# Attention with relative positions: high and low parts of the row and column logits interleaved in memory

**Profile.** The page is one execution under the profiler, slowest core; times in us unless marked ns, Lnnn a source line. Parts: engine busy times, 40 slices in busy tenths (PEclk is TensorE's granted clock), DMA queues, the critical chain, the costliest instruction groups (busy, mean ns, idle before and its releaser), DMA issues. The chain is left out here.

```text
span 2060.3 us, 29415 instructions; the slowest of 8 cores (2049.4 to 2060.3 us)
## 1 busy us (share of the span) xinstructions
PE 1911.6 (93%) x10734; PEld 1224.4 (59%) x10734; DVE 1491.8 (72%) x1789; ACT 770.4 (37%) x1471; POOL 231.1 (11%) x383
## 2 busy tenths in 40 slices
PE   2998989989928999999999999999999999999977
PEld 1877777889914545555555555555555554555657
DVE  5755655468827879888888887888888887665524
ACT  1444433100013434444444443444444444444431
POOL 0000000000011121212121211111111111111100
PEclk9999999999969999999999999999999999999988
DMA  5355566664275663534363535344353435332123
GB/s 175 126 158 144 144 158 172 196 134 93 70 156 125 154 126 90 144 98 105 94 161 79 128 87 130 101 119 99 97 136 93 101 86 151 100 95 57 35 56 106
DMA packets 191430, 241.01 MB, mean 117 GB/s; under 512 B 28435, under 2 KB 179575, under 8 KB 189063
## 3 DMA queue, kind: packets, MB, share of 16 engines
q1 hardware_dynamic: 161304, 197.33, 37.8%
q0 software_dynamic: 15104, 34.47, 6.7%
q10 hardware_dynamic: 14880, 7.35, 1.4%
HBM read 170.77 MB, written 68.27 MB: 116 GB/s over the span
## 5 line engine op out<-in xcount | busy, mean ns | idle before, releaser
L1417 ACT ACTIVATE attend_prob<-attend_s 128x480 f32<-128x480 f32 (+1 forms) x1080 | 540.9, 552 | 765.6 <-PE attend_s L1334 765.3
L1452 DVE TENSOR_REDUCE attend_part_max<-attend_guest 128x1 f32<-128x768 f32 x540 | 507.8, 954 | 163.2 <-PE attend_guest L1231 162.3
L1484 DVE TENSOR_TENSOR attend_prob_sum<-attend_prob_sum,attend_prob 128x960 f32<-128x960 f32 (+1 forms) x480 | 536.7, 1118 | 40.4 <-ACT attend_prob L1417 38.0
L1306 PE MATMUL attend_sum<-attend_prob,attend_v 128*64 128x480 f32 (+1 forms) x2160 | 538.5, 577 | 0.0
L1333 PE MATMUL attend_s<-attend_q_block,attend_k_block 128*128 128x480 f32 (+1 forms) x1080 | 418.0, 387 | 53.5 <-DMA attend_v<-v_scratch 32.3
L1334 PE MATMUL attend_s<-attend_q_block,attend_k_block 113*128 113x480 f32 (+1 forms) x1080 | 405.1, 375 | 0.0
L1231 PEld LDWEIGHTS attend_guest<-attend_ka,attend_qa 128*128 128x128 f32 x1080 | 169.4, 189 | 326.3 <-DVE attend_part_max L1452 207.3
L1231 PE MATMUL attend_guest<-attend_ka,attend_qa 128*128 128x384 f32 x1080 | 323.8, 381 | 0.0
L1333 PEld LDWEIGHTS attend_s<-attend_q_block,attend_k_block 128*128 128x128 f32 x1080 | 205.1, 190 | 149.6 <-issue 95.9
L1334 PEld LDWEIGHTS attend_s<-attend_q_block,attend_k_block 113*128 113x128 f32 x1080 | 206.2, 191 | 13.4
L1306 PEld LDWEIGHTS attend_sum<-attend_prob,attend_v 128*64 128x64 f32 x2160 | 109.1, 135 | 164.2 <-issue 128.4
(11 more groups left out here) (149 smaller groups left out, 1279.8 us busy)
## 6 DMA issues: line engine op xcount, KB each, us to landing
attend_q_block<-row_logits_scratch SPq DMA_DIRECT2D x720, 30.0 KB
attend_k_block<-k_split_scratch SPq DMA_DIRECT2D x108, 192.0 KB, 3.9
attend_q_block<-q_split_scratch SPq DMA_DIRECT2D x48, 360.0 KB
q_split_scratch<-prepare_qk_split SPq DMA_DIRECT2D x24, 480.0 KB, 3.7
k_split_scratch<-prepare_qk_split SPq DMA_DIRECT2D x48, 240.0 KB, 3.8
attend_q_block<-q_split_scratch SPq DMA_DIRECT2D x48, 240.0 KB
row_logits_scratch<-prepare_row_split SPq DMA_DIRECT2D x72, 144.0 KB, 3.1
column_logits_scratch<-prepare_column_split SPq DMA_DIRECT2D x12, 864.0 KB, 9.8
```

Of the source, the lines that this page charges most:

```text
L1306: mm = nc.tensor.matmul(psO[s * D:(s + 1) * D, 0:QN[c]], v[:, key_tile(t), s * D:(s + 1) * D], prob[:, (n * SLOTS + m) % NPB, s, 0:QN[c]], ...
L1417: nc.scalar.activation(prob[:, (n * SLOTS + m) % NPB, s, 0:QN[c]], psS[(2 * m + s) % NSB][:, 0:QN[c]], ACT.Exp).then_inc(exped, 1)
L1452: nc.vector.tensor_reduce(part_max[:, half, t, j:j + 1], psG[g][:, :, 0:HN], mybir.AxisListType.XY, ALU.max).then_inc(guest_read, 1)
L1484: nc.vector.tensor_tensor(sums, sums, prob[:, buf, :, 0:QN[c]], ALU.add).then_inc(added, 1)
```

**Starting point.**

| | value |
| --- | --- |
| median of the runs | 2063.21 us |
| profiled execution, its own time | 2062.99 us |
| its span, slowest core (range of the cores) | 2060.3 us (2049.4 to 2060.3) |
| TensorE matmul busy | 1911.6 us, 93% |
| VectorE busy | 1491.8 us, 72% |
| ScalarE busy | 770.4 us, 37% |
| sync engine's DMA queue q1 | 161304 packets, 197.33 MB, 37.8% of the 16 DMA engines |
| `attend`: matmuls of the scores | 597 to 1948 us of the span |

**Computes.**

```python
def layer0(x):            # x: 2 x 48 x 48 x 768, twelve heads of 64, S = 2304 tokens
    qkv = x.reshape(B, S, 768) @ qkv_w + qkv_b
    attn = einsum('bqc,bkc->bqk', q * scale, k)
    rel_h = einsum('bhwc,hkc->bhwk', r_q, Rh)      # row logits: 48 for each query
    rel_w = einsum('bhwc,wkc->bhwk', r_q, Rw)      # column logits: 48 for each query
    attn = attn + rel_h[..., :, None] + rel_w[..., None, :]
    return softmax(attn) @ v                       # then @ proj_w + proj_b
x = x + layer0(group_norm(x))
x = x + layer1(group_norm(x))   # rfft2, two small complex layers, irfft2
```

**Patch.** The two scratch tensors get another order of axes: row logits from (part, 48 rows) to (6 groups, part, 8 rows), column logits from (part, 48 columns) to (3 groups, part, 16 columns). The 8 high and 8 low rows that a key tile needs then follow each other, as do the 16 + 16 column rows. `load_rows` becomes one DMA of 16 rows where two of 8 were issued, and a chunk's queries are loaded in 8 DMAs where it took 12. The stores of `prepare` go the other way: one DMA for each part where one took both. The first load of `prepare`'s `qa` takes three DMAs for the row logits where it took one.

```diff
@@ scratch
-    relH = scratch("row_logits_scratch", (NP, 2, 2, H, S))
-    relW = scratch("column_logits_scratch", (NP, 2, 2, W, S))
+    relH = scratch("row_logits_scratch", (NP, 2, KI, 2, KR, S))
+    relW = scratch("column_logits_scratch", (NP, 2, KG, 2, KW, S))
@@ prepare, store_rel (and the same for w_hl)
                         for s in range(2):
-                            sp.dma_start(relH[o, s].rearrange("a r q -> r a q")[:, :, g * RQ * W:(g + 1) * RQ * W],
-                                         h_hl.bitcast(F32)[s * D:s * D + H, b]).then_inc(h_stored[b], 16)
+                            for part in range(2):
+                                sp.dma_start(relH[o, s, :, part, :, g * RQ * W:(g + 1) * RQ * W],
+                                             h_hl.bitcast(F32)[s * D:s * D + H, b, part]).then_inc(h_stored[b], 16)
@@ prepare, load_qa
-                    for dst, src in ((d[D:D + H], every_group(relH[0, s, 0, :, cols])),
-                                     (d[0:D], every_group(qHL[0, s * D:(s + 1) * D, 0, cols])),
-                                     (d[D + H:P], relW[0, s, 0].rearrange("(j k) q -> k j q", j=KG)[:, :, cols])):
+                    for j in range(KG):
+                        sp.dma_start(d[D:D + H, j], relH[0, s, :, 0, :, cols]).then_inc(qa_loaded[p % 2], 16)
+                    for dst, src in ((d[0:D], every_group(qHL[0, s * D:(s + 1) * D, 0, cols])),
+                                     (d[D + H:P], relW[0, s, :, 0].rearrange("j k q -> k j q")[:, :, cols])):
@@ attend
-        QL, KL = 12, 7
+        QL, KL = 8, 7
-        def load_rows(sp, n, c, i, j, part, done):
+        def load_rows(sp, n, c, i, j, done):
             cols = slice(Q0[c], Q0[c] + QN[c])
-            at = D + 2 * KW + part * KR
-            sp.dma_start(q1.bitcast(F32)[at:at + KR, :, j, cols], both(relH, n, part)[i * KR:(i + 1) * KR, :, cols]
-                         ).then_inc(done, 16)
+            sp.dma_start(q1.bitcast(F32)[D + 2 * KW:D + 2 * KW + 2 * KR, :, j, cols],
+                         relH[n, :, i].rearrange("s a k q -> (a k) s q")[:, :, cols]).then_inc(done, 16)
@@ attend, load_q (two steps of each where there were four)
+            elif step < 6:
+                src = relW[n, s].rearrange("j a k q -> (a k) j q")[:, :, cols]
+                dst = q1.bitcast(F32)[D:D + 2 * KW, s, :, cols]
             else:
+                src = every_group(relH[n, s, 0].rearrange("a k q -> (a k) q")[:, cols])
+                dst = q1.bitcast(F32)[D + 2 * KW:D + 2 * KW + 2 * KR, s, :, cols]
@@ attend, pair
                         if i + 1 < KI:
-                            for part in range(2):
-                                load_rows(sp, n, c, i + 1, j, part, rows_loaded[j])
+                            load_rows(sp, n, c, i + 1, j, rows_loaded[j])
```

More of the change, by code:

```diff
@@ L332, in prepare @@
         NREL_ALL = PAIRS * RGROUPS
-        QAL0 = 3
+        QAL0 = KG + 2
         HN = GK // 2
@@ L385, in load_wv @@
                         sp.wait_ge(rel_lo, 2 * NREL_ALL)
-                        sp.wait_ge(w_stored, PAIRS * 32)
+                        sp.wait_ge(w_stored, PAIRS * 64)
                         for i in range(NHB):
-                            sp.wait_ge(h_stored[i], PAIRS * RG // NHB * 32)
+                            sp.wait_ge(h_stored[i], PAIRS * RG // NHB * 64)
                         sp.wait_ge(lo_set, PRODUCT_AT[PAIRS, QC - 1] + 1)
@@ L416, in store_rel @@
                         for s in range(2):
-                            sp.dma_start(relW[o, s].rearrange("a r q -> r a q"), w_hl.bitcast(F32)[s * D:s * D + W]
-                                         ).then_inc(w_stored, 16)
+                            for part in range(2):
+                                sp.dma_start(relW[o, s, :, part], w_hl.bitcast(F32)[s * D:s * D + W, part]
+                                             ).then_inc(w_stored, 16)
                 for i in range(4):
@@ L631, in round_rel @@
                         if m >= NHB:
-                            act.wait_ge(h_stored[m % NHB], m // NHB * 32)
+                            act.wait_ge(h_stored[m % NHB], m // NHB * 64)
                     elif g == RG and o >= 1:
-                        act.wait_ge(w_stored, o * 32)
+                        act.wait_ge(w_stored, o * 64)
                     for s in range(2):
@@ L903, in attend @@
         a_view = aD[0:LAST].rearrange("o p q -> p o q")
-        def both(d, n, part):
-            return d[n, :, part].rearrange("s k q -> k s q")
         def tile_bank(tile):
@@ L937, in load_q @@
                 dst = q1.bitcast(F32)[0:D, s, :, cols]
[L938 to L942, removed]
-            else:
[L944 to L947, removed]
+            elif step < 6:
+                src = relW[n, s].rearrange("j a k q -> (a k) j q")[:, :, cols]
+                dst = q1.bitcast(F32)[D:D + 2 * KW, s, :, cols]
+            else:
+                src = every_group(relH[n, s, 0].rearrange("a k q -> (a k) q")[:, cols])
+                dst = q1.bitcast(F32)[D + 2 * KW:D + 2 * KW + 2 * KR, s, :, cols]
             sp.dma_start(dst, src).then_inc(q_loaded[c], 16)
@@ L972, in load_strip @@
         def load_strip(eng, n, s, half, j):
-            eng.dma_start(qa[s].bitcast(F32)[D + H:P], relW[n, s, 0].rearrange("(j k) q -> j k q", j=KG)[
-                j, :, half * HALF:(half + 1) * HALF]).then_inc(qa_loaded[s], 16)
+            eng.dma_start(qa[s].bitcast(F32)[D + H:P], relW[n, s, j, 0][:, half * HALF:(half + 1) * HALF]).then_inc(qa_loaded[s], 16)
         def load_qa(eng, n, s, half):
@@ L981, in load_qa @@
             d = qa[s].bitcast(F32)
-            eng.dma_start(d[D:D + H], relH[n, s, 0, :, cols]).then_inc(qa_loaded[s], 16)
+            eng.dma_start(d[D:D + H], relH[n, s, :, 0, :, cols]).then_inc(qa_loaded[s], 16)
             eng.dma_start(d[0:D], qHL[n, s * D:(s + 1) * D, 0, cols]).then_inc(qa_loaded[s], 16)
@@ L1070, in pair @@
                             load_max(sp, n, 1)
-                        if c in (1, 2) and t >= QL:
-                            load_q(sp, n, QC - 1, (c - 1) * (KT - QL) + t - QL)
+                        if c in (1, 2) and t >= KT - QL // 2:
+                            load_q(sp, n, QC - 1, (c - 1) * (QL // 2) + t - (KT - QL // 2))
                         if first and c < 3 and 3 <= t < 3 + QL:
@@ L1324, in pair @@
                         if i >= 1:
-                            pe.wait_ge(rows_loaded[j], (n * QC + c) * ((KI - 1) * 32) + i * 32)
+                            pe.wait_ge(rows_loaded[j], (n * QC + c) * ((KI - 1) * 16) + i * 16)
                         cols = slice(Q0[c], Q0[c] + QN[c])
```

**Outcome.** Run time went up by 4.8%.

The kernel after takes 2161.82 us at the median (2159.19 at the least) where the kernel before takes 2063.21: the ratio is 1.0482, 95% interval 1.04 to 1.0564. The profiled executions lie as far apart: spans of 2060.3 us before and 2160.7 us after, 100.4 us. The change made the kernel slower, by far more than the range of the prediction allowed. Some executions of these kernels take some per cent longer, with the cores of a die at a lower granted clock (one of the kernel before took 2287.67 us); all medians and ratios here leave them out.

The account below looks back on a forecast made before the run. TensorE was taken to set the pace in attend, at 2.38 us a slot. The sum was 2063 - 10 (row-load waits) - 2 (start of attend) - 1 (clock) + 2 (first guest) = 2052 us, range 2036 to 2066.

Parts of the forecast that it names:

- TensorE sets the pace of a slot in attend: In attend, a slot takes 2.38 us with TensorE's matmuls busy throughout; halving the load issues there shortens nothing.
- Half of the 21 us of waits for row logits: In attend, TensorE's ten waits for row loads, 21.2 us, were to halve behind fewer issues: 10 us less.
- The start of attend: TensorE's 28.5 us wait for attend's first loads: four of 12 issues go, a gain of at most 2 us.
- The 1 us of clock: In attend, shorter TensorE waits were to give back a little clock, as matmuls run slower after a wait: 1 us.
- The first guest of the first stage: In prepare, four DMAs more are issued ahead of the first guest, whose wait is 7.2 us: about 2 us more.
- the doubled stores: In prepare, where the queue waits over 200 us for VectorE; the doubled stores got no term in the sum.
- The way named for a slower result: In prepare, stores by groups of 8 rows land later, split buffers free later, TensorE's 22.2 us wait doubles: 2074 us.

**Why the prediction was wrong.**

The prediction was 2052 us, and the kernel took 2161.82.

**The main cause.** The column logits' stores of the first stage, 12 before and 24 after, went from 48 evenly spaced rows to three groups of 16 rows that are spaced apart, and with that from the whole set of DMA engines to about three of them. While TensorE stood waiting on them, the DMA engines were 0.19 to 0.21 busy at 77 to 82 GB/s, where the kernel before shows 0.94 at 178 GB/s while it stores the same columns. A tile's 1.77 MB then take 26.8 us from the first packet to the last, where they took 12.7; the next tile's row stores queue behind them, the three buffers of row splits stay taken, and TensorE waits up to 20.0 us at each of five tile changes: 97.5 us in all against 22.2. The kernel before with nothing changed but its column stores, to three spaced groups, took 2148.51 us; the kernel after with the column stores cut into runs of 16 rows, 48 stores more, took 2073.29. The profile names no engine for a packet, so that there are three is read from the share and from the packets, of which exactly three were under way for 8.72 of 9 us.

The Trainium skill states the rule, in "DMA: Bandwidth & Descriptors", section "Why a DMA increments its semaphore by 16 and not by 1": a DMA runs on the largest number of engines up to 16 that divides the slowest dimension (of a size above 1) of both its access patterns. That is 3 for three groups against 48 partitions, a share of 0.1875, and the trace agrees with 0.19 to 0.21. By the same rule the row stores, to six groups of 8, have 6 engines, and the trace agrees: of the 17.2 us between 95 and 120 us in which packets of row stores (1536 bytes) ran, six were under way for 7.6 and more than seven for 0.2, where in the kernel before more than seven were for 7.1 of 9.8.

**Point by point.**

- That TensorE sets the pace of a slot in attend, so that fewer load issues there shorten nothing, held: 2.38 us a slot before and after, though a slot's row load was issued in 0.30 us in place of 0.73.
- Half of the 21 us of waits for row logits was to go, 10 us, and did not. They were 27.1 us after. In a kernel with the loads merged and the stores to evenly spaced rows (high and low part in turn for each row) they were 21.2, the same as before, and its time of 2059.99 us (ratio 0.9973, interval 0.9938 to 1.0007) cannot be told from that of the kernel before. Fewer issues did not make these waits shorter. Their growth goes with the row logits in six groups: over the eight cores they are 23.6 to 30.0 us in the kernel after and 25.3 to 30.2 with its column stores in runs of 16 rows, and 17.4 to 24.7 in the three kernels with evenly spaced row logits; through which transfer was not tried.
- The start of attend was to gain 2 us: the wait was 28.5 us and became 27.8, which is less than the cores differ among themselves (27.9 to 30.4 us before). The 1 us of clock that shorter waits were to give back fell with them.
- The first guest of the first stage was to wait 2 us longer for its loads: it waited 3.0 us longer (10.2 for 7.2). The size was near by luck, as the reason given, four loads more in the queue, does not hold: with as many loads from evenly spaced rows it waited 6.9 us.
- That the doubled stores lie in a stage where the queue waits over 200 us for VectorE, and so cost nothing, is the step that failed: the sum had no term for them. It priced the stores by their issue alone. As many stores to evenly spaced rows indeed cost nothing that shows, but the column stores were also slower in the DMA engines. Of the loss of 98.6 us (4.82%) that made 85.3 us (3.94%) when it alone was done to the kernel before, and all but 0.28% went when it alone was undone in the kernel after.
- The way named for a slower result, late stores that keep the split buffers taken, was the mechanism, but was put on the stores in groups of 8 rows and sized at 22 us. It was mainly the column stores in groups of 16 that held up the row stores, and the wait grew by 75 us.

The difference of the spans, 100.4 us, can be added up from the two traces. The waits for row splits make 75.3 of it, those for k's rows 12.7, the first guest 3.0, and row logits less the start of attend 1.4 (5.9 less 4.5); 92.4 in all. The wait for k's rows belongs to the column stores too: it is 14.2 us with them alone in spaced groups, and 2.4 with them in runs of 16 rows. TensorE's matmuls were busy 1918.9 us in place of 1911.6, 7.3 us more for as many instructions. After each of the five waits the granted clock was at 0.50, the lower of its two levels, which may be a part of it. But it was so after two of the five shorter waits of the kernel before as well, and the 32 small matmuls that come first took 1.56 us behind the long waits and 1.52 to 1.56 behind the short ones. The kernel with merged loads and evenly spaced stores, without the long waits, was busy 1916.2 us; so what the 7.3 us come from is not shown.

With the column stores in runs of 16 rows the kernel is still 0.28% over the kernel before (interval 0.13 to 0.43%). Its first guest waits 12.0 us where it waited 7.2, its waits for row logits in the second stage are 30.2 us where they were 21.2, and its row stores and the loads of the first guest's row logits still have six groups; which of these makes the difference was not tried.

**What could have been read ahead.** The kernel before already has the wait: 22.2 us of TensorE for row splits, at the same five places, and 53.1 us of ScalarE for row stores to land. A wait that a store ends on the way to TensorE is where a change of that store's shape has to be priced, and the diff showed its outermost dimension going from 48 to 3 and 6.

**What to carry to other kernels.**

When a layout in memory is changed to make loads better, look at what its stores become: not their number, but the slowest dimension of their access patterns. If rows that were evenly spaced fall into a few spaced groups, the DMA may run on only as many engines as there are groups; here a mean DMA share of about 3/16 while every engine waited was its mark. Another order of axes may have both: here, with high and low part in turn for each row, the loads stay merged and the stores keep 48 even rows.

**What the runs showed of the hardware.**

- Issues in the sync engine's queue are held up when the stores ahead drain slowly: one row store of the kernel after took 16.18 us to issue, where the median of these stores is 690 ns. A queue that shows as issuing may be waiting.

```profile
251.65 16.18 SPq L413 DMA_DIRECT2D row_logits_scratch<-prepare_row_split  x1
```

- Fewer packets at a time are each faster, but not by enough. A packet of 9216 bytes took 347 ns at the median with three under way (the kernel after, 79 GB/s); in the two kernels that had up to 16 under way it took 680 ns (the kernel before, 178 GB/s) and 884 ns (column stores in runs of 16 rows, 193 GB/s from 132 to 138 us).

- A store to spaced groups is also slower to issue: at the median 0.69 us for the row stores of 72 KB to six groups, and 0.43 us for the same 72 KB to 48 even rows (duration ns min/median/max; the kernel after, then the kernel with high and low part in turn). In this kernel no cost of that shows by itself.

```profile
L413 SPq DMA_DIRECT2D row_logits_scratch<-prepare_row_split x144: 670/690/16175, 96.2 to 401.1; - x144
```

```profile
L413 SPq DMA_DIRECT2D row_logits_scratch<-prepare_row_split x144: 302/428/2380, 97.4 to 319.7; - x144
```
